# A two-layer decoder on 8 Trainium2 cores: cross attention with keys on partitions instead of queries

## The chip, the cores and the metric

The kernel runs on the 8 cores of one Trainium2 chip. Every core handles 64 of the 512 sequence positions of each of 4 batch entries (256 rows) and its own copy of 4 more rows that layer 0 needs; the cores don't talk to each other. The metric is the device time of the slowest core in microseconds (us). Engines in the profile: PE is TensorE, DVE is VectorE, ACT is ScalarE, POOL is GpSimd, SP issues the transfers.

## What is computed

Two decoder layers, each with pre-norm self attention, cross attention and a mixture of experts. Only cross attention is touched. Cut to it, per layer:

```python
q = norm(x) @ W_q                      # x: (4, 512, 256); layer 0: 8 heads of 64, layer 1: 16 heads of 64
k, v = ctx @ W_k, ctx @ W_v            # ctx: (4, 1601, 192), the same for both layers
s = (q @ k.T) * 64 ** -0.5             # (4, heads, 512, 1601); layer 0 masks keys by mask_BxS2
x = x + softmax(s) @ v @ W_o + b_o
```

The kernel never forms `k` or `v`: it multiplies `W_k` into the queries, so that scores are (queries with 192 columns) times the context, and multiplies the weighted sums of the context (192 columns) by `W_v` afterwards. Products are made near float32 accuracy out of `fp32r` operands, each split in a rounded high part and the low rest: high times high, high times low and low times high.

## The kernel before

Stages follow each other with a barrier of all engines between them. Per layer: `norm`, `cross_queries` (queries turned into the 192-column form, split into high and low), `cross_blocks` (scores, softmax, weighted sums), `cross_output`. A pass takes 8 heads, so layer 0 has one pass and layer 1 two (`halves`), each with its own `cross_queries`, `cross_blocks` and `cross_output`.

`cross_blocks` works on blocks of 128 queries (2 heads of one batch entry, 64 positions each), `NJ` blocks per batch entry: 4, and in layer 0 a fifth with 8 rows for the extra positions. That is 20 + 16 + 16 = 52 blocks. **Queries lie on partitions.** Per block:

- TensorE, `scores` (L968): 4 chunks of 402 keys, 5 matmuls each, into PSUM banks 0 to 3. Weights are the queries, the 402 moving columns the keys.
- VectorE, `least` (L1109): the smallest negated score of each row, read straight from PSUM. ScalarE (L1073): the exponential of the four banks into `PR`, with the row's bound as its bias and the row's sum as a by-product.
- TensorE, `turn` (L983): 13 transposes of `PR`, so that keys come onto partitions. ScalarE, `lift` (L1043): the rounded high part `TH` from PSUM. VectorE, `lower` (L1104): the low part `TL` = PSUM minus `TH`.
- TensorE, `values` (L997, L998): 13 tiles of keys, `TH` with 384 columns (context high and low) and `TL` with 192.
- `US` (L1151), two transposes back (L1005), `UT` split, six matmuls by `W_v` (L1017), two copies to `OT`.

The context of the next batch entry is brought in ahead: SP loads it, ScalarE makes the high part (`split_high`), GpSimd the low part (`split_low`, L702, L705, L714) in pieces of up to 1,608 columns.

Each engine runs its own list in the order written; semaphores join them. In step `n` TensorE does the scores of block `n` with the transposes of block `n - 1` between them, then the values of `n - 1`.

Of the kernel before, what the change touches and what calls it, by code (L numbers as in the profile page):

```python
# [42 lines left out]
NH = (KT + 1) // 2  # L43


def rows_of(kt):
    return min(P, S2 - kt * P)


def raw(ap):  # L50
    return ap.bitcast(F32)


class Core:
# [540 lines left out]
    def cross(self, layer, halves, tiles, after=None, finish=None):  # L595

        extra = layer == 0  # L600
        with self.room() as sb:
            g = self.g = {}
            for n in ("A", "BL", "CM", "DM"):
                g[n] = sb(n, [P, 2, KP], F32R)
            g["NA"] = sb("NA", [P, 2, KT, 2 * CC], F32R)
            g["raw_in"] = sb("raw_in", [P, 2, KP])
            g["mask"] = sb("mask", [DH + 1, KP], U8)
            for n in ("QA", "QL", "QC", "QD"):
                g[n] = sb(n, [P, B, PAIRS, P], F32R)
                g[n + "0"] = sb(n + "0", [P, B, HG], F32R)  # L610
            g["WV"] = sb("WV", [P, 2, 2, HG * DH], F32R)
            g["OT"] = sb("OT", [P, PAIRS, ALL])
            g["WO"], g["BO"] = sb("WO", [P, PAIRS, C]), sb("BO", [P, C])
            W3 = [P, CK, (TT + 1) * P]
            HT = sb("HH", W3, F32R), sb("HL", W3, F32R)
            for half in range(halves):
                with self.room() as sb2:
                    WQR, WKR = sb2("WQR", [P, CK, HG * DH]), sb2("WKR", [P, PAIRS, C])

                    def ahead(sp):  # L620
                        self.load_queries(sp, layer, half, WQR, WKR)
                        if half == 0:
                            self.load_first(sp, layer)

                    if half == 0:
                        with self.room() as sb3:
                            self.norm(tiles, HT[0], sb3("Hn", [P, TT + 1, C]), ahead, HT[1])
                    else:
                        self.cross_output(layer, extra, ahead)
                    self.cross_queries(layer, half, HT, extra, WQR, WKR)  # L630
                last = half + 1 == halves
                self.cross_blocks(layer, extra, B if last else B + 1, after if last else None)
# [1030 lines left out]
```

## Time and profile before

| what | value |
|---|---|
| time, median of 3 runs | 1027.28 us (1026.48 to 1030.46) |
| span of the profiled execution, slowest core (4) | 1025.1 us, the page gives no other time for it |
| spans of the eight cores | 1010.3 to 1025.1 us |
| PE busy | 823.7 us (80%) |
| DVE busy | 542.2 us (53%) |
| ACT busy | 475.0 us (46%) |
| POOL busy | 267.0 us (26%) |
| mean granted TensorE clock, core 4 | 0.886 of 2.4 GHz |

The profile is of one execution on core 4. Its span is 2.2 us under the median of the runs. Busy time is a mean over stages with different limits, so the sections below read it stage by stage.

### The profile page before, as it was taken

The page shows a single profiled execution, that of the slowest core. Times are in us where ns is not written, and L with a number is a line of the kernel's source. Part 1 is how long each engine was busy: PE and PEld are TensorE (multiplying, and loading weights), DVE is VectorE, ACT ScalarE, POOL GpSimd, SP SyncE. Part 2 cuts the span into 40 slices and gives each one's busy share as a digit, 9 for nine tenths or more (in the row PEclk, how much of TensorE's full clock was granted, in tenths as well). Part 3 has the DMA queues.
Part 4 walks back from the last instruction along what each step waited for, and adds up shares of the span by engine and source line. Part 5 has one row for each costly group of instructions (what it writes and reads, how often), then busy time and mean ns, then how long its engine had stood idle before and what let it go on. Part 6 is the DMA issues. An engine that isn't in the chain of part 4 may idle for free. (4 is left out here: it accounts for less than half of the span.)

```text
span 1025.1 us, 14095 instructions; the slowest of 8 cores (1010.3 to 1025.1 us)
## 1 busy us (share of the span) xinstructions
PE 823.7 (80%) x4962; PEld 738.2 (72%) x4962; DVE 542.2 (53%) x1307; ACT 475.0 (46%) x958; POOL 267.0 (26%) x157
## 2 busy tenths in 40 slices
PE   2677777895489999999645359999996699999967
PEld 2666666674388888888533359999995699999955
DVE  5558767753535454554356435454553555555544
ACT  3354444531655555534210356656553465565430
POOL 0835233320632323100030245224230043241000
PEclk9889888897679999999777569999997699999986
DMA  7022544321532111000030432122111321210220
GB/s 216 1 57 82 151 141 119 113 73 45 173 112 69 51 65 51 1 1 1 2 123 1 146 115 86 57 89 81 35 51 44 103 83 60 88 51 16 68 82 11
DMA packets 42575, 74.71 MB, mean 73 GB/s; under 512 B 3781, under 2 KB 31946, under 8 KB 42506
## 3 DMA queue, kind: packets, MB, share of 16 engines
q1 hardware_dynamic: 42506, 73.81, 23.0%
q8 instruction: 41, 0.67, 0.3%
q14 instruction: 28, 0.23, 0.1%
HBM read 69.34 MB, written 4.46 MB: 72 GB/s over the span
## 5 line engine op out<-in xcount | busy, mean ns | idle before, releaser
L997 PE MATMUL banks<-NA,TH 128*128 128x384 f32 (+2 forms) x676 | 201.9, 365 | 0.0
L1104 DVE TENSOR_TENSOR TL<-banks,TH 128x512 fp32r<-128x512 f32 (+1 forms) x208 | 114.9, 553 | 115.8 <-ACT TH L1043 115.6
L1043 ACT ACTIVATE TH<-banks 128x512 fp32r<-128x512 f32 (+1 forms) x208 | 101.5, 490 | 151.1 <-PE banks L983 150.5
L998 PE MATMUL banks<-NA,TL 128*128 128x192 f32 (+2 forms) x676 | 170.8, 253 | 0.0
L1073 ACT ACTIVATE PR<-banks,mneg 128x804 f32<-128x804 f32 (+1 forms) x104 | 95.9, 927 | 82.1 <-DVE mneg L1144 82.1
L997 PEld LDWEIGHTS banks<-NA,TH 128*128 128x128 f32 (+2 forms) x676 | 122.7, 182 | 6.8 <-issue 1.1
L998 PEld LDWEIGHTS banks<-NA,TL 128*128 128x128 f32 (+2 forms) x676 | 124.8, 185 | 0.2
L1109 DVE TENSOR_REDUCE mx<-banks 128x2 f32<-128x804 f32 (+1 forms) x104 | 102.4, 985 | 27.9 <-PE banks L968 27.7
L968 PE MATMUL banks<-DM,QD 65*128 65x402 f32 (+1 forms) x208 | 92.4, 444 | 23.4 <-PEq L97 16.4
L983 PE MATMUL banks<-ident,PR 128*128 128x128 f32 (+2 forms) x676 | 107.2, 272 | 3.3 <-DVE UT L1156 2.5
L983 PEld LDWEIGHTS banks<-ident,PR 128*128 128x128 f32 (+2 forms) x676 | 84.2, 142 | 15.6 <-issue 7.4
L1151 DVE SCALAR_TENSOR_TENSOR US<-banks,rec,UL 128x192 f32<-128x192 f32 (+1 forms) x52 | 21.7, 417 | 136.5 <-ACT UL L1082 136.5
L714 POOL TENSOR_TENSOR NA<-raw_in,NA 128x1344 fp32r<-128x1344 f32 (+1 forms) x20 | 57.7, 2883 | 118.9 <-ACT NA L693 118.9
L702 POOL TENSOR_TENSOR BL<-raw_in,A 128x1608 fp32r<-128x1608 f32 x10 | 36.2, 3622 | 180.0 <-ACT A L686 180.0
L968 PE MATMUL banks<-A,QA 128*128 128x402 f32 (+1 forms) x208 | 75.4, 362 | 0.0
L968 PE MATMUL banks<-A,QL 128*128 128x402 f32 (+1 forms) x208 | 74.8, 360 | 0.0
L968 PE MATMUL banks<-BL,QA 128*128 128x402 f32 (+1 forms) x208 | 74.5, 358 | 0.0
L968 PE MATMUL banks<-CM,QC 128*128 128x402 f32 (+1 forms) x208 | 74.4, 358 | 0.0
L438 PE MATMUL banks<-SS,FS 128*128 128x256 f32 x384 | 62.5, 320 | 14.5 <-DVE SS L529 14.5
L438 PEld LDWEIGHTS banks<-SS,FS 128*128 128x128 f32 x384 | 56.3, 222 | 16.5 <-issue 16.5
L1017 PE MATMUL banks<-UT,WV 64*128 64x128 f32 (+3 forms) x312 | 53.3, 291 | 17.9 <-DVE TL L1104 10.8
L1017 PEld LDWEIGHTS banks<-UT,WV 64*128 64x128 f32 (+1 forms) x312 | 43.9, 193 | 31.2 <-issue 19.9
(253 smaller groups left out, 1579.6 us busy)
## 6 DMA issues: line engine op xcount, KB each, us to landing
raw_in<-in_ctxA SPq DMA_DIRECT2D x12, 804.0 KB, 4.8
raw_in<-in_ctxC SPq DMA_DIRECT2D x12, 804.0 KB, 4.4
first<-in_w_in SPq DMA_DIRECT2D x16, 512.0 KB, 6.4
second<-in_w_out1T SPq DMA_DIRECT2D x16, 512.0 KB, 7.4
raw_in<-in_ctxN SPq DMA_DIRECT2D x12, 672.0 KB, 4.0
raw_in<-in_ctxN SPq DMA_DIRECT2D x12, 576.0 KB, 3.7
we<-wep SPq DMA_DIRECT2D x16, 256.0 KB, 8.0
NA<-we SPq DMA_DIRECT2D x16, 256.0 KB, 4.6
```

Of the source, the lines that this page charges most:

```text
L438: last = pe.matmul(J[:, m * C:(m + 1) * C], FS[:, h % 2, u, k, m * P:(m + 1) * P], SS[:, h % 2, v, k, :], start=(i == 0 and m == 0 and k = ...
L702: ins = pool.tensor_tensor(g["BL"][:, s, :], x[:, 0, :], raw(g["A"][:, s, :]), ALU.subtract)
L714: ins = pool.tensor_tensor(low, src, raw(high), ALU.subtract)
L968: last = pe.matmul(bank[c][0:r, 0:CH], x, k, start=(i == 0), stop=(i == len(parts) - 1))
L983: last = pe.transpose(J[0:k, o:o + r], PR[0:r, n % 2, t * P:t * P + k], ident[0:r, 0:r])
L997: pe.matmul(J[0:r, 0:2 * CC], TH[0:k, t * r:(t + 1) * r], NA[0:k, b % 2, t, :], start=(t == 0), stop=False)
L998: last = pe.matmul(J[0:r, 0:CC], TL[0:k, t * r:(t + 1) * r], NA[0:k, b % 2, t, 0:CC], start=False, stop=(t == KT - 1))
L1017: last = pe.matmul(J[:, i * r:(i + 1) * r], WV[0:rr, u, k, p * P:(p + 1) * P], U[0:rr, v, k, :], start=(m == 0), stop=(m == len(products) ...
L1043: act.activation(TH[0:k, t0 * r:t1 * r], TB[i % 2][0:k, 0:(t1 - t0) * r], ACT.Copy).then_inc(high, 1)
L1073: act.activation(PR[0:r, n % 2, 2 * hf * CH:2 * (hf + 1) * CH].rearrange("p (c k) -> p c k", c=2), SBK[0:r, 2 * hf:2 * hf + 2, 0:CH], ACT. ...
L1104: dve.tensor_tensor(TL[0:k, t0 * r:t1 * r], TB[i % 2][0:k, 0:(t1 - t0) * r], raw(TH[0:k, t0 * r:t1 * r]), ALU.subtract).then_inc(low, 1)
L1109: dve.tensor_reduce(mx[0:r, n % 2, 2 * hf:2 * hf + 2], SBK[0:r, 2 * hf:2 * hf + 2, 0:CH], AX.X, ALU.min).then_inc(mx_done, 1)
```

## The change

`cross_blocks` is written anew with **keys on partitions**. A unit is 256 queries (4 heads of one batch entry; the last unit of a batch entry in layer 0 has 8 more columns): 8 units in layer 0, 16 in layer 1, which is done in one pass now. The 1,601 keys go in 7 chunks of two 128-key tiles (the last has 65 keys), so there are 56 + 112 steps. Scores come out with keys on partitions, which takes the 13 transposes per block away. In return the maximum over keys runs across partitions: VectorE takes a running maximum of the chunks (`most`), TensorE transposes it, VectorE reduces it, TensorE spreads it back over the partitions, VectorE copies it to `MB`. A ring of 10 chunks `SX` in SBUF holds the scores meanwhile (`SLAG` 8 steps); then VectorE subtracts `MB` in place (`lessen`), ScalarE takes one exponential in place, VectorE copies it to the rounded `TH` and subtracts for `TL` (`lower`). The sums of the exponentials come out of the matmul as one more column (`NW` = 386). The division moves to GpSimd (`scale`). Context pieces are now made chunk by chunk (`keys_low`, `context_low`).

```diff
+SLAG, VLAG = 8, 10
+SRING, THR, TLR = 10, 3, 2
...
+        pool.tensor_tensor(g["BL"][:, i, 0:w], x[:, 0, 0:w], raw(g["AC"][:, i, 0, 0:w]), ALU.subtract).then_inc(done, 1)
+        pool.wait_ge(done, 2 * n + 1)
+        pool.tensor_tensor(g["AC"][DH:P, i, 1, 0:w], x[DH:P, 1, 0:w], raw(g["AC"][DH:P, i, 1, 0:w]), ALU.subtract).then_inc(done, 1)
...
+                    pool.tensor_scalar(US[0:r, x, 0:CC], UR[0:r, x, :], rec[0:r, x:x + 1], None, ALU.mult)
+                    pool.tensor_scalar(US[0:r, x, CC:2 * P], UR[0:r, x, P:CC], rec[0:r, x:x + 1], None, ALU.mult).then_inc(us_ready, 1)
...
             @block.tensor
+                        parts = [(AC[:, i, 0, at], 0), (AC[:, i, 0, at], 1), (BL[:, i, at], 0), (AC[:, i, 1, at], 2), (AC[:, i, 1, at], 3)]
+                        for n, (keys, x) in enumerate(parts):
+                            last = pe.matmul(banks[0:m, 2 * (k % 2) + j, 0:width(u)], keys, Q[:, b, x, cols], start=(n == 0), stop=(n == len(parts) - 1))
...
-                        last = pe.transpose(J[0:k, o:o + r], PR[0:r, n % 2, t * P:t * P + k], ident[0:r, 0:r])
...
             @block.scalar
-                            act.activation(PR[0:r, n % 2, 2 * hf * CH:2 * (hf + 1) * CH].rearrange("p (c k) -> p c k", c=2),
-                                           SBK[0:r, 2 * hf:2 * hf + 2, 0:CH], ACT.Exp, bias=mneg[0:r, n % 2:n % 2 + 1], scale=-1.0,
+                        last = act.activation(SX[0:m, k % SRING, 0:n, 0:w], banks[0:m, 2 * (k % 2):2 * (k % 2) + n, 0:w], ACT.Copy)
...
+                    act.wait_ge(sub_done, k + 1)
+                    act.activation(SX[0:m, k % SRING, 0:n, 0:w], SX[0:m, k % SRING, 0:n, 0:w], ACT.Exp).then_inc(exped, 1)
...
+                    if 0 <= k - SLAG < S:
+                        exponential(k - SLAG)
+                    if k < S:
+                        evacuate(k)
...
             @block.vector
-                    dve.tensor_tensor(TL[0:k, t0 * r:t1 * r], TB[i % 2][0:k, 0:(t1 - t0) * r], raw(TH[0:k, t0 * r:t1 * r]), ALU.subtract).then_inc(low, 1)
...
+                        ins = dve.tensor_tensor(MX[0:m, 0:n, 0:w], MX[0:m, 0:n, 0:w], SX[0:m, k % SRING, 0:n, 0:w], ALU.max)
...
+                    x = SX[0:m, k % SRING, 0:n, 0:w]
+                    dve.tensor_tensor(x, x, MB[0:m, 0:w].unsqueeze(1).to_broadcast([m, n, w]), ALU.subtract).then_inc(sub_done, 1)
...
+                    dve.tensor_copy(TH[0:m, k % THR, 0:n, 0:w], SX[0:m, k % SRING, 0:n, 0:w]).then_inc(th_done, 1)
+                    dve.wait_ge(th_done, k + 1)
+                    dve.tensor_tensor(TL[0:m, k % TLR, 0:n, 0:w], SX[0:m, k % SRING, 0:n, 0:w], raw(TH[0:m, k % THR, 0:n, 0:w]), ALU.subtract).then_inc(tl_done, 1)
...
+                    if 0 <= k - SLAG < S:
+                        lessen(k - SLAG)
+                    if 0 <= k - SLAG - 1 < S:
+                        lower(k - SLAG - 1)
+                    if k < S:
+                        most(k)
```

VectorE's list in the middle of a pass, before: the rest of one block (here `banks` is PSUM, every other name is in SBUF).

```order
L1104 TENSOR_TENSOR TL<-banks,TH 128x512
L1109 TENSOR_REDUCE mx<-banks 128x2
L1104 TENSOR_TENSOR TL<-banks,TH 128x512
L1117 COPY OT<-banks 64x64
L1118 COPY OT<-banks 64x64
L1104 TENSOR_TENSOR TL<-banks,TH 128x512
L1109 TENSOR_REDUCE mx<-banks 128x2
L1144 TENSOR_REDUCE mneg<-mx 128x1
L1104 TENSOR_TENSOR TL<-banks,TH 65x128
L1151 SCALAR_TENSOR_TENSOR US<-banks,rec,UL 128x192
```

The same engine after, in layer 1, in the step where a unit's weighted sums are complete and the one ahead of it.

```order
L1141 TENSOR_TENSOR SX<-SX,MB 128x512
L1149 CAST TH<-SX 128x512
L1151 TENSOR_TENSOR TL<-SX,TH 128x512
L1128 TENSOR_TENSOR MX<-MX,SX 128x512
L1190 RECIPROCAL rec<-banks 128x1
L1191 TENSOR_TENSOR UR<-banks,UL 128x192
L1190 RECIPROCAL rec<-banks 128x1
L1191 TENSOR_TENSOR UR<-banks,UL 128x192
L1141 TENSOR_TENSOR SX<-SX,MB 128x512
L1149 CAST TH<-SX 128x512
L1151 TENSOR_TENSOR TL<-SX,TH 128x512
L1128 TENSOR_TENSOR MX<-MX,SX 128x512
```

Nearly every instruction of VectorE read one operand from PSUM; now a step's four large ones read SBUF alone, three of them with two SBUF inputs.

GpSimd's list in layer 0's pass, before: one batch entry's context.

```order
L702 TENSOR_TENSOR BL<-raw_in,A 128x1608
L705 TENSOR_TENSOR CM<-raw_in,CM 64x1608
```

GpSimd after, in the same pass, around the end of a unit.

```order
L949 TENSOR_SCALAR US<-UR,rec 8x192
L950 TENSOR_SCALAR US<-UR,rec 8x64
L668 TENSOR_TENSOR BL<-RA,AC 128x256
L670 TENSOR_TENSOR AC<-RA,AC 64x256
L683 TENSOR_TENSOR NA<-RN,NA 128x192
L668 TENSOR_TENSOR BL<-RA,AC 128x256
L670 TENSOR_TENSOR AC<-RA,AC 64x256
```

A few long instructions per batch entry have become 21 short ones per batch entry, and two more per block.

## Rows read from the trace of the kernel before

**Rows 1.** Windows: length, busy us of PE, PEld, DVE, ACT, POOL; granted clock, DMA.

```profile
283.00:503.00 220.00, 209.50 (x1340) 185.05 (x1340) 104.58 (x280) 108.45 (x236) 43.79 (x15) 0.96 0.13 41
603.00:789.00 186.00, 172.10 (x1080) 162.79 (x1081) 91.63 (x232) 104.64 (x205) 52.55 (x20) 0.95 0.21 66
810.00:991.00 181.00, 169.06 (x1072) 159.87 (x1072) 89.36 (x225) 95.47 (x194) 39.40 (x15) 0.96 0.19 61
789.00:810.00 21.00, 13.19 (x90) 12.39 (x88) 11.68 (x27) 9.07 (x24) 1.86 (x2) 0.74 0.28 87
55.00:245.00 190.00, 145.32 (x822) 124.06 (x820) 125.72 (x217) 84.11 (x148) 59.95 (x49) 0.86 0.34 102
```

**Rows 2.** Timeline of TensorE inside layer 1's first pass: start, us, instructions.

```profile
617.82 0.60 PE L983 MATMUL banks<-ident,PR 128*128 128x128 f32 x4
618.18 0.43 PE L968 MATMUL banks<-DM,QD 65*128 65x402 f32 x1
618.44 0.35 PE L968 MATMUL banks<-A,QA 128*128 128x402 f32 x1
618.63 0.34 PE L968 MATMUL banks<-A,QL 128*128 128x402 f32 x1
...
619.54 0.36 PE L997 MATMUL banks<-NA,TH 128*128 128x384 f32 x1
...
619.84 0.36 PE L997 MATMUL banks<-NA,TH 128*128 128x384 f32 x1
```

**Rows 3.** Timeline of TensorE: 256-column matmuls at full and at half clock.

```profile
41.92 0.40 PE L265 MATMUL banks<-W,HH 128*128 128x256 f32 x2
42.16 0.28 PE L265 MATMUL banks<-W,HL 128*128 128x256 f32 x1
...
217.27 2.90 PE L438 MATMUL banks<-SS,FS 128*128 128x256 f32 x12 [0.56 <-DVE SS L529]
```

**Rows 4.** Timeline of VectorE: two back-to-back instructions with both inputs in SBUF.

```profile
275.56 0.67 DVE L870 TENSOR_TENSOR WV<-OT,WV 128x512 fp32r<-128x512 f32 x1
276.16 0.67 DVE L871 TENSOR_TENSOR WV<-OT,WV 64x512 fp32r<-64x512 f32 x1
```

**Rows 5.** Timeline of VectorE and GpSimd in the self-attention stage.

```profile
94.38 1.22 DVE L535 TENSOR_SCALAR PR<-PR,sums 128x512 f32<-128x512 f32 x1
95.28 2.52 POOL L367 TENSOR_TENSOR FS<-first,FS 128x1024 fp32r<-128x1024 f32 x1
95.53 3.36 DVE L529 TENSOR_TENSOR SS<-second,SS 128x1024 fp32r<-128x1024 f32 x1
...
105.60 0.49 DVE L535 TENSOR_SCALAR PR<-PR,sums 128x512 f32<-128x512 f32 x1
...
106.00 1.22 DVE L529 TENSOR_TENSOR SS<-second,SS 128x1024 fp32r<-128x1024 f32 x1
```

**Rows 6.** Timeline: GpSimd, ScalarE and VectorE in `cross_blocks`, layer 1.

```profile
679.19 2.66 POOL L714 TENSOR_TENSOR NA<-raw_in,NA 128x1152 fp32r<-128x1152 f32 x1 [7.56 <-ACT NA L693]
...
680.12 0.60 ACT L1043 ACTIVATE TH<-banks 128x512 fp32r<-128x512 f32 x1 [1.07 <-PE banks L983]
...
680.75 0.69 DVE L1104 TENSOR_TENSOR TL<-banks,TH 128x512 fp32r<-128x512 f32 x1 [1.51 <-ACT TH L1043]
```

**Rows 7.** Groups by shape, ScalarE and VectorE: busy us, mean ns of one.

```profile
L1104 DVE TENSOR_TENSOR TL<-banks,TH 128x512 fp32r<-128x512 f32 x144 | 99.0, 687 | 110.6 <-ACT TH L1043 110.4
...
L507 ACT ACTIVATE PR<-banks,mneg 128x512 f32<-128x512 f32 x33 | 22.6, 685 | 29.6 <-DVE mneg L563 29.6
...
L1151 DVE SCALAR_TENSOR_TENSOR US<-banks,rec,UL 128x192 f32<-128x192 f32 x48 | 20.0, 418 | 123.2 <-ACT UL L1082 123.2
```

**Rows 8.** Groups by shape and one timeline row, GpSimd.

```profile
L714 POOL TENSOR_TENSOR NA<-raw_in,NA 128x1152 fp32r<-128x1152 f32 x10 | 26.7, 2673 | 66.8 <-ACT NA L693 66.8
...
L781 POOL TENSOR_TENSOR X<-X,BO 128x256 f32<-128x256 f32 x5 | 3.5, 725 | 0.2
...
532.93 0.92 POOL L1282 TENSOR_SCALAR wo<-wo,alpha 128x256 f32<-128x256 f32 x1
```

More of the change, by code:

```diff
@@ L593, in _, with cross @@
                     dve.tensor_tensor(X[0:n, t, :], bank[t][0:n, 0:C], X[0:n, t, :], ALU.add).then_inc(x_done, 1)
-    def cross(self, layer, halves, tiles, after=None, finish=None):
+    def cross(self, layer, tiles, after=None, finish=None):
         extra = layer == 0
+        NP = 4 if extra else 8
+        QW = NP * P + (2 * NP if extra else 0)
         with self.room() as sb:
             g = self.g = {}
[L603 to L632, printed above, removed]
-            self.cross_output(layer, extra, None if after is None else lambda sp: after(sp, 1))
@@ L787, in _ @@
+                pool.wait_ge(bo_in, 16)
+                for t in range(tiles):
+                    pool.tensor_tensor(X[:, t, :], X[:, t, :], g["BO"][:, :], ALU.add).then_inc(x_based, 1)
+                for q in range(NCH):
+                    pool.wait_ge(n_high, q + 1)
+                    self.context_low(pool, q, n_low)
             @block.tensor
@@ new lines, in _ @@
+                for k in range(STEPS):
+                    u, i = unit_of(k - VLAG - NCH)
+                    if i == 0 and 0 <= u < NU2:
+                        for j in range(blocks(u)):
+                            scale(u, j)
+                    if k in keys_at:
+                        q = keys_at[k]
+                        pool.wait_ge(k_high, q - NCH + 1)
+                        self.keys_low(pool, q, k_low, q - NCH)
+                    if k in context_at:
+                        q = context_at[k]
+                        pool.wait_ge(n_high, q - NCH + 1)
+                        self.context_low(pool, q, n_low)
@@ new lines, in values @@
+                def values(k):
+                    u, i = unit_of(k)
+                    b = u // NG
+                    pe.wait_ge(tl_done, k + 1)
+                    if b >= 1 and u % NG == 0:
+                        pe.wait_ge(n_low, NCH * (b - 1) + i + 1)
+                    for j in range(tiles_of(i)):
+                        t = 2 * i + j
+                        m = rows_of(t)
+                        for n in range(blocks(u)):
+                            if i == 0 and j == 0 and u >= 1:
+                                old = block_index(u - 1, n) if n < 2 else block_index(u - NG, n)
+                                if old >= 0:
+                                    pe.wait_ge(u_added, old + 1)
+                            r = rows(n)
+                            q = slice(n * P, n * P + r)
+                            J = bank[4 + n]
+                            pe.matmul(J[0:r, 0:NW], TH[0:m, k % THR, j, q], NA[0:m, t, :], start=(t == 0), stop=False)
+                            last = pe.matmul(J[0:r, 0:CC + 2], TL[0:m, k % TLR, j, q], NA[0:m, t, 0:CC + 2], start=False, stop=(t == KT - 1))
+                    last.then_inc(v_ready, 1)
@@ L1557, in run @@
         W3 = [P, CK, (TT + 1) * P]
-        self.cross(0, 1, own)
+        self.cross(0, own)
         with self.room() as sb:
```

811 lines of the change are left out of this document (409 added, 402 removed).

## The prediction

> **What bounds the kernel now.** I read the windows first. The three `cross_blocks` stages take 220, 186 and 181 us [rows 1], together 587 us of the span of 1025.1 us. In them TensorE is busy 209.5, 172.1 and 169.1 us, 94% of the time, at a granted clock of 0.95 to 0.96, while VectorE is at about half. So TensorE is the bound there, and nothing else is worth much. The 32 blocks of layer 1 take 367 us, 22.9 us for two, the four batch entries of layer 0 55 us each (five blocks).
>
> Then the timeline of TensorE inside a block, since the mean length of a matmul in a pipeline says little: what counts is start to start. A matmul of 402 columns costs 0.19 us, four transposes 0.36 us, a pair of `values` matmuls (384 and 192 columns) 0.30 us [rows 2]. For two blocks that is 40 x 0.19, and 8 x 0.08 more for the slower masked one (0.26 us), = 8.2 us of scores, 26 x 0.09 = 2.3 us of transposes, 26 x 0.30 = 7.8 us of values, the rest small ones.
>
> **TensorE after.** A unit is two such blocks. Scores are 13 tiles x 5 matmuls of 256 columns. Two of these take 0.24 us at the full clock [rows 3], so 65 x 0.12 = 7.8 us. Values stay 26 pairs, 7.8 us. The transposes go; 8 small ones (0.7 us) and 10 matmuls by `W_v` (0.12 us each, an estimate between a transpose and 256 columns) stay. Sum 17.5 us a unit against 22.9 us. Were TensorE still the bound, 24 units would give about 5 us each, over 100 us in all. It is not.
>
> **VectorE after.** The work that TensorE loses comes back on VectorE, with 28 large instructions per unit where two blocks had 12. Two back-to-back 128x512 subtractions out of SBUF start 0.60 us apart and last 0.67 us [rows 4]. The copy to `TH` isn't in the trace: the nearest row is a 128x512 one-input instruction from SBUF to SBUF, 0.49 us [rows 5]; at worst it costs the 0.67 us of a two-input one. I take 0.49 us, since it is one-input, and 0.04 us for the wait behind it. Per unit: 17 full instructions (6 `lessen`, 6 for `TL`, 5 `most`) x 0.60 = 10.2, 6 copies x 0.53 = 3.2, five half ones (the chunk of one tile and the last maximum) about 0.35 each = 1.8, the reduction and copy of the maximum 0.8, two reciprocals and additions 0.9 (a 192-column one lasts 0.42 us [rows 7]), four subtractions for `UT` 1.0, four small copies 0.8. Sum 18.7 us, already more than TensorE's 17.5.
>
> On top come waits. In each step VectorE and ScalarE form a ring, because ScalarE takes the exponential of chunk k-8 ahead of the evacuation of chunk k: `lessen` 0.67, exponential 0.69 (the PSUM one [rows 7]; its in-place form isn't shown), evacuation 0.60 (as L1043 [rows 6]), `most` 0.60. The two on ScalarE overlap a little, each hand-over costs 0.03 us [rows 6], so the ring is about 2.5 us where VectorE's own work is 2.35 us. Per unit four such steps lose 0.15 each, the step with the new unit's maximum 0.45 for the spread and 0.7 for the ring. With that a unit is 20.5 us. In layer 0 the evacuation is two instructions (0.1 us a step) and there is one spare PSUM bank instead of two, so VectorE waits 1 us for the first projection: 22 us, and 23.5 us with the 8 columns.
>
> Without anything else: layer 1, 16 x 20.5 + 11 (eight steps of 1.3 us ahead, 6 us behind, less 5 for last steps without `most`) = 339 us; layer 0, 4 x (22 + 23.5) + 11 = 193 us. Sum 532 us, against 587 us: a gain of 55 us.
>
> **What takes it back: the port.** In the self-attention stage a VectorE subtraction with two SBUF inputs lasts 1.22 us alone, but 3.36 us when it starts while GpSimd is in a subtraction: GpSimd's ends at 97.80, and 1.1 us later VectorE's is done. The one-input instruction goes from 0.49 to 1.22 us in the same way, and GpSimd's next then starts at 95.28 and lasts 2.52 us [rows 5]. They don't share, they take turns. A subtraction that reads PSUM isn't touched: 0.69 us in the middle of a GpSimd one [rows 6], against a mean of 0.687 [rows 7]. That is why GpSimd was free until now in `cross_blocks`, and isn't afterwards: of VectorE's 2.35 us per step all are SBUF to SBUF.
>
> The Trainium skill, SBUF — State Buffer, § Who interferes with whom, says the same as a rule: the second read port is an exclusive lock for a whole instruction, for two SBUF inputs and for two-port modes. By that rule at its fullest all of GpSimd's work would be added to VectorE's.
>
> GpSimd's work in the new stages: a 256-column subtraction 0.73 us; 384 columns about 1.0 us, between that and 2.67 us for 1152; a multiplication by a per-row factor 0.92 us for 256 columns [rows 8], so about 0.75 and 0.45 us for 192 and 64. Per batch entry 12 x 0.73 + 2 x 0.35 + 6 x 1.0 + 0.6 = 16 us, six times = 97 us; `scale` 52 x 1.2 = 62 us. Sum 159 us. Nothing of it costs if it falls into VectorE's waits or its PSUM instructions, all of it if never. VectorE waits about 0.15 us a step, so a 0.73 us turn costs some 0.58; the second `scale` of a unit meets `lessen` in full, the first is half under the additions. That gives 12.7 us per batch entry (76 us) and 1.9 us a unit plus the small ones (49 us): **125 us**.
>
> **TensorE's clock.** TensorE would be busy 17.5 us of some 26 us, 67%. In the stage from 55 to 245 us it is busy 76% and the granted clock is 0.86 [rows 1]. At the lower level (1.2 GHz) 12 matmuls of 256 columns take 2.90 us, 0.21 us each [rows 3], and a whole step some 4.3 us, longer than VectorE's. Such stretches lose time while they last. I take 20 us; 0 to 60.
>
> **Outside.** Layer 1's second pass loses its own output and query stage, 21 us [rows 1]; the longer query stage for 16 heads takes back about 12 us, the longer output 3, the finer context pieces on GpSimd in layer 0's query stage 2. Net -4 us.
>
> **Sum.** 532 + 125 + 20 = 677 against 587: +90, less 4: +86 on the profiled execution's 1025.1 us = 1111 us. The runs' median is 2 us above that span: **1113 us**, slower by 8%. Ends: with 0 for port and clock 968 us; with all 159, clock 60 and the copy at 0.67 us (144 x 0.15 = some 20 us) about 1210 us.
>
> **Rivals.**
> - *GpSimd's turns are hidden and the transposes' gain stays (faster).* VectorE has a unit's 3.5 us of PSUM work and 1.8 us of waits, GpSimd 2.4 us of `scale` per unit and 97 us of context work spread over all steps. For it: GpSimd isn't needed soon, so it can be late. Against: it takes a free port at once, as in [rows 5], and VectorE's next then waits. Time 968 to 1020 us. It decides as soon as port and clock together cost less than 59 us, 37% of GpSimd's 159. Chance 0.20.
> - *TensorE's clock falls for half of the time or more (slower still).* Steps are then TensorE's, 4.3 us; a unit at 1.2 GHz is about 31 us. At half of 24 units that is 60 us above my sum: 1150 to 1200 us. For it: waits of several us in the context phases. Against: a slowed TensorE is busy all the time, and in 55 to 245 us it came back each time. Chance 0.12.
> - *Gain and loss cancel.* Port and clock cost 54 to 64 us. Chance 0.04.
> - *My forecast*, turns mostly paid by VectorE: 0.64, with its own range of 1045 to 1160 us.
>
> **How the numbers follow.** A difference under 0.5% (5 us) can't be told from none here. Faster has the first rival, 0.20; same 0.04; slower the rest, 0.76. The range leaves out the lower part of the first rival (0.12) and the top of the second (0.07): 1005 to 1185 us.
>
> **What the profile after would show.** VectorE the busiest engine of the stages, over 85%, and TensorE at 65 to 75% with a lower clock than 0.95; TensorE's `values` waiting for `TL`. `lessen` and `most` at 0.67 us when GpSimd is idle and 1.2 to 1.6 us in steps where L668, L670 or L683 run; GpSimd's short ones stretched likewise. Layer 1's stage about 420 us, layer 0's about 255 us. Steps without GpSimd at 2.5 us. I am wrong if those instructions keep 0.67 us beside GpSimd, if the plain step isn't 2.5 us but that of TensorE, or if VectorE waits for the spread maximum for much longer than 0.5 us per unit. The Trainium skill, VectorE: DVE Perf Modes, § The perf-mode tier table, has fp32 `tensor_copy` at twice the rate in SBUF and `tensor_tensor` at the plain one, which the 0.49 and 0.67 us agree with; an L1149 of 0.67 us would refute the former.

## The result, and the profile after

The changed kernel takes 1075.94 us (median of 4 runs, 1075.33 to 1076.59); the kernel before took 1028.87 us (1026.48 to 1033.78) beside it. The ratio is 1.0441, 95% interval 1.0395 to 1.0487: slower by 4.4%. I had predicted 1113 us, slower by 8%, with a range of 1005 to 1185 us. The direction and the range held. The working did not hold as well: two terms of my sum were wrong by 42 and 78 us, in opposite directions, and the experiments show which. So part of the good number is luck. In some executions of a kernel the cores of one die show a lower granted clock and take longer (in one version below 0.78 against 0.87, and 1065.9 against 1041.5 us); the ratios leave such executions out, the medians given beside them don't.

The page after, its first part (busy time, share of the span, instructions). The profiled execution's own time was 1076.59 us.

```profile
span 1075.0 us, 14594 instructions; the slowest of 8 cores (1064.2 to 1075.0 us)
PE 780.1 (73%) x4858; PEld 699.3 (65%) x4858; DVE 757.5 (70%) x1609; ACT 430.1 (40%) x921; POOL 335.9 (31%) x366
```

Windows of the same kernel, columns as in [rows 1]: the whole `cross_blocks` of layer 0, that of layer 1, then single units, from one `lessen` of a unit's first chunk to the next unit's: a plain unit of layer 1, one with new keys, and a wide one (264 columns) with new keys of layer 0.

```profile
290.80:532.50 241.70, 185.80 (x1220) 167.86 (x1220) 178.43 (x364) 103.12 (x243) 90.89 (x103) 0.90 0.14 42
655.10:1036.50 381.40, 317.85 (x2160) 300.24 (x2160) 320.66 (x672) 157.16 (x331) 105.35 (x127) 0.92 0.13 39
686.60:707.70 21.10, 18.35 (x137) 17.25 (x137) 18.95 (x42) 8.49 (x18) 3.17 (x4) 1.00 0.00 1
707.70:733.40 25.70, 19.50 (x138) 18.73 (x137) 22.55 (x43) 11.81 (x25) 14.40 (x18) 0.93 0.22 66
354.20:386.30 32.10, 23.13 (x147) 21.30 (x145) 24.91 (x47) 14.98 (x36) 19.93 (x24) 0.84 0.20 55
```

From the first to the last working instruction the stages of `cross_blocks` took 218.8, 181.5 and 179.3 us before, 579.6 us together. (The windows of [rows 1], from which I took 587 us, reach a little over the stages' ends.) Now they take 241.7 + 381.4 = 623.1 us, 43.5 us more. All else took 1025.1 - 579.6 = 445.5 us before and takes 1075.0 - 623.1 = 451.9 us, 6.4 us more. TensorE was busy 94 to 96% of these stages, counted from their exact ends, now 77 and 83%; VectorE rose from about half to 74 and 84%. In the plain unit VectorE is busy 18.95 of 21.1 us. The bound has moved to VectorE, as predicted.

A plain step of layer 1, in the stage's first unit, where nothing but the four large instructions of VectorE and the two of ScalarE is done:

```profile
671.38 0.68 DVE L1141 TENSOR_TENSOR SX<-SX,MB 128x512 f32<-128x512 f32 x1
...
672.10 0.63 ACT L1067 ACTIVATE SX<-SX 128x512 f32<-128x512 f32 x1 [1.36 <-DVE SX L1141]
...
672.63 0.58 ACT L1060 ACTIVATE SX<-banks 128x512 f32<-128x512 f32 x1
...
673.24 0.69 DVE L1128 TENSOR_TENSOR MX<-MX,SX 128x512 f32<-128x512 f32 x1
673.85 0.68 DVE L1141 TENSOR_TENSOR SX<-SX,MB 128x512 f32<-128x512 f32 x1
```

From one `lessen` to the next it is 2.46 to 2.49 us, and `most` starts when the evacuation has ended (672.63 + 0.58 = 673.21). A later plain unit has only two such steps; the other five, which also hold the additions, the `UT` parts, the copies or the maximum, take 3.0 to 3.7 us, 21.1 us in all.

VectorE's groups by shape after: busy us, mean ns of one, idle before.

```profile
L1141 DVE TENSOR_TENSOR SX<-SX,MB 128x512 f32<-128x512 f32 x120 | 94.5, 788 | 2.4
L1151 DVE TENSOR_TENSOR TL<-SX,TH 128x512 fp32r<-128x512 f32 x120 | 88.2, 735 | 4.1
L1149 DVE CAST TH<-SX 128x512 fp32r<-128x512 f32 x120 | 61.3, 511 | 0.0
L1128 DVE TENSOR_TENSOR MX<-MX,SX 128x512 f32<-128x512 f32 x80 | 55.6, 695 | 14.2 <-ACT SX L1057 5.8 <-ACT SX L1060 2.7
```

The timeline of one step with new keys, layer 0: start, length, instruction, idle time before it.

```profile
313.94 0.73 POOL L668 TENSOR_TENSOR BL<-RA,AC 128x256 fp32r<-128x256 f32 x1 [1.49 <-ACT AC L661]
314.00 1.22 DVE L1141 TENSOR_TENSOR SX<-SX,MB 128x512 f32<-128x512 f32 x1
314.75 1.08 POOL L670 TENSOR_TENSOR AC<-RA,AC 64x256 fp32r<-64x256 f32 x1
315.14 0.97 DVE L1149 CAST TH<-SX 128x512 fp32r<-128x512 f32 x1
315.25 0.63 ACT L1067 ACTIVATE SX<-SX 128x512 f32<-128x512 f32 x1 [1.46 <-DVE SX L1141]
315.79 0.84 ACT L1057 ACTIVATE SX<-banks,mb 128x264 f32<-128x264 f32 x2
316.14 0.69 DVE L1151 TENSOR_TENSOR TL<-SX,TH 128x512 fp32r<-128x512 f32 x1
316.75 0.70 DVE L1128 TENSOR_TENSOR MX<-MX,SX 128x528 f32<-128x528 f32 x1
```

Here one sees the turns that [rows 5] promised. `lessen` starts just after GpSimd and ends at 315.22 instead of 314.69; GpSimd's next, started at 314.75, can't work until then and takes 1.08 us instead of the 0.72 us of the shortest L670 of this shape; the copy, which takes 0.42 us alone, then waits for GpSimd and takes 0.97. One also sees what I had not counted. The step's last VectorE instruction, `most`, could not have started before the evacuation's end (315.79 + 0.84 = 316.63) in any case, and this follows the exponential, which follows `lessen`. It started at 316.75, 0.12 us behind that. So most of what the copy lost lay in the shadow of that chain: of two lost stretches, 0.53 and 0.55 us, the step paid about one. It takes 3.37 us where a step without GpSimd takes 2.76 us: 0.61 us for two turns. I had priced them at 1.16.

GpSimd's order gives a wait that I had not foreseen. The timeline in a wide unit:

```profile
362.24 2.06 POOL L683 TENSOR_TENSOR NA<-RN,NA 128x384 fp32r<-128x384 f32 x1
364.27 1.74 POOL L949 TENSOR_SCALAR US<-UR,rec 128x192 f32<-128x192 f32 x1
366.00 0.44 POOL L950 TENSOR_SCALAR US<-UR,rec 128x64 f32<-128x64 f32 x1
...
366.58 0.66 PE L1026 MATMUL banks<-ident,US 128*128 128x128 f32 x2 [2.83 <-POOL US L950]
...
367.76 0.29 DVE L1169 TENSOR_TENSOR UT<-banks,UT 128x128 fp32r<-128x128 f32 x1 [2.30 <-ACT UT L1079]
```

The unit's result was added at 361.91, but GpSimd still had keys and context ahead of the division. TensorE idles 2.83 us for it, and VectorE then 2.30 us.

### The profile page after: what moved, and what is told of

It reads as the page before. It is cut to its first block and busy times, and to the rows that moved or that the text cites. A ratio compares the mean times of both kernels' runs of the same rounds, so it can differ in the third digit from the quotient of the medians.

```text
span 1075.0 us, 14594 instructions; the slowest of 8 cores (1064.2 to 1075.0 us)
## 1 busy us (share of the span) xinstructions
PE 780.1 (73%) x4858; PEld 699.3 (65%) x4858; DVE 757.5 (70%) x1609; ACT 430.1 (40%) x921; POOL 335.9 (31%) x366
## 5 line engine op out<-in xcount | busy, mean ns | idle before, releaser
L981 PE MATMUL banks<-Q,AC 128*128 128x256 f32 (+3 forms) x1248 | 234.2, 302 | 16.4 <-PEq L107 15.7
L1002 PE MATMUL banks<-NA,TH 128*128 128x386 f32 (+2 forms) x676 | 224.7, 385 | 29.5 <-DVE UR L1191 23.6
L1067 ACT ACTIVATE SX<-SX 128x512 f32<-128x512 f32 (+3 forms) x168 | 101.7, 605 | 297.5 <-DVE SX L1141 297.5
L981 PEld LDWEIGHTS banks<-Q,AC 128*128 128x128 f32 (+1 forms) x1248 | 191.6, 200 | 18.9 <-issue 16.2
L1003 PE MATMUL banks<-NA,TL 128*128 128x194 f32 (+2 forms) x676 | 177.0, 262 | 0.0
L1141 DVE TENSOR_TENSOR SX<-SX,MB 128x512 f32<-128x512 f32 (+3 forms) x168 | 128.3, 764 | 2.9
L1151 DVE TENSOR_TENSOR TL<-SX,TH 128x512 fp32r<-128x512 f32 (+3 forms) x168 | 115.3, 686 | 5.8
L981 PE MATMUL banks<-Q,BL 128*128 128x256 f32 (+3 forms) x312 | 92.4, 296 | 0.0
L1128 DVE TENSOR_TENSOR MX<-MX,SX 128x512 f32<-128x512 f32 (+2 forms) x120 | 79.7, 664 | 17.4 <-ACT SX L1057 8.7
L1149 DVE CAST TH<-SX 128x512 fp32r<-128x512 f32 (+3 forms) x168 | 78.8, 469 | 0.8 <-PE banks L1003 0.7
L1033 PE MATMUL banks<-UT,WV 128*128 128x128 f32 (+1 forms) x260 | 43.2, 304 | 14.7 <-DVE UT L1170 12.6
L1033 PEld LDWEIGHTS banks<-UT,WV 128*128 128x128 f32 x260 | 39.4, 225 | 19.5 <-DVE UT L1170 17.9
```

Of the source, the lines that this page charges most:

```text
L981: last = pe.matmul(banks[0:m, 2 * (k % 2) + j, 0:width(u)], keys, Q[:, b, x, cols], start=(n == 0), stop=(n == len(parts) - 1))
L1002: pe.matmul(J[0:r, 0:NW], TH[0:m, k % THR, j, q], NA[0:m, t, :], start=(t == 0), stop=False)
L1003: last = pe.matmul(J[0:r, 0:CC + 2], TL[0:m, k % TLR, j, q], NA[0:m, t, 0:CC + 2], start=False, stop=(t == KT - 1))
L1033: last = pe.matmul(J[:, x * n:(x + 1) * n], WV[:, v, h, cols], T[:, part, :], start=(m == 0), stop=(m == 4))
L1067: act.activation(SX[0:m, k % SRING, 0:n, 0:w], SX[0:m, k % SRING, 0:n, 0:w], ACT.Exp).then_inc(exped, 1)
L1128: ins = dve.tensor_tensor(MX[0:m, 0:n, 0:w], MX[0:m, 0:n, 0:w], SX[0:m, k % SRING, 0:n, 0:w], ALU.max)
```

## The experiments

Theories: (A) as on record, VectorE pays nearly every turn of GpSimd, and without them the kernel would be 55 us faster in these stages than before; (B) the turns cost about half of that, 64 us when worked out from the steps above, and the pace of everything else is set by VectorE and its chain with ScalarE; (C) TensorE at its lower clock sets part of the pace; (D) GpSimd's late results, not its turns, cost.

### Without GpSimd's low parts, without its division, without both

```
-        w = keys_of(i)
+        w = min(most, keys_of(i))
...
-        pool.tensor_tensor(g["NA"][:, 2 * i:2 * i + n, CC + 2:NW], g["RN"][:, q % RAWS, 0:n, :],
-                           raw(g["NA"][:, 2 * i:2 * i + n, 0:CC]), ALU.subtract).then_inc(done, 1)
+        pool.tensor_tensor(g["NA"][:, 2 * i:2 * i + n, CC + 2:CC + 2 + most], g["RN"][:, q % RAWS, 0:n, 0:most],
+                           raw(g["NA"][:, 2 * i:2 * i + n, 0:most]), ALU.subtract).then_inc(done, 1)
...
-                    pool.tensor_scalar(US[0:r, x, 0:CC], UR[0:r, x, :], rec[0:r, x:x + 1], None, ALU.mult)
+                    pool.tensor_scalar(US[0:r, x, 0:2], UR[0:r, x, 0:2], rec[0:r, x:x + 1], None, ALU.mult)
```

(`most` is 2 where `cross_blocks` calls them; the second multiplication is cut likewise.)

> Left out: GpSimd's subtractions that make the low parts of keys and context inside cross_blocks (batches 1 to 3) work on 2 columns instead of 64 to 384, so that they hardly take time; everything else, the waits too, stays. Theory of the prediction (VectorE pays nearly every turn of GpSimd): these turns cost 76 us, so 1076 - 76 = 1000 us. Theory from the steps after (a keys step in layer 0 costs 0.61 us more than a plain one, not 1.16; units with context work in layer 1 are 1.6 to 5.6 us longer than plain ones): 27 us in each layer, so about 1022 us, with VectorE at 0.69 us for every subtraction of 128x512. Rival (the turns fall into waits that the ring of ScalarE and VectorE leaves anyway): over 1060 us.

> Left out: the division of the block's result, GpSimd's two multiplications per block run on 2 columns instead of 192 and 64. Theory of the prediction: they cost 49 us, so 1027 us, and a plain unit of layer 1 falls from 21.1 to about 19.2 us. Theory from the steps after (a plain unit is 21.1 us although it holds four such instructions; most of them fall under the additions that read PSUM and under the ring): 10 us, so 1066 us, the unit 20.7 us. Rival (TensorE waits for the scaled result, most of all in layer 0 where GpSimd has context work ahead of it in its queue): more than 20 us, all of it in layer 0.

> Left out: both of GpSimd's kinds of work, the low parts and the division. This is the kernel without any turn of the port in cross_blocks. Theory of the prediction: 1076 - 125 = 951 us. Theory from the steps after: 54 + 10 = 64 us less, 1012 us, so still not clearly faster than 980, because VectorE's own instructions and the ring with ScalarE fill a unit of 20.5 us. If the two costs overlap (GpSimd's queue is late because of one and delays the other), the sum of the two single runs' gains is more than this one's; if each only counts once the other is gone, it is less.

Measured: 1035.99 us without the low parts (ratio to before 1.0049, 1.0031 to 1.0068), 1064.02 us without the division (1.0317, 1.0292 to 1.0342), 1029.38 us without both (0.9978, 0.9959 to 0.9996). So the low parts cost 40 us, the division 12 us, both together 46.6 us. Theory A, with 125 us, is off by the factor 2.7. Theory B had 54, 10 and 64 us: nearer, but too much for the low parts. The division costs 12 us while the low parts are there and 6.6 us (1035.99 - 1029.38) when they aren't. A difference of this size would fit theory D, but it isn't clear of the noise: each of the two has some 3 to 5 us on either side by the intervals.

The page's first lines, the two whole `cross_blocks` stages, and VectorE's groups without both:

```profile
span 1025.5 us, 14594 instructions; the slowest of 8 cores (1012.7 to 1025.5 us)
PE 761.4 (74%) x4858; PEld 682.7 (67%) x4858; DVE 717.9 (70%) x1609; ACT 427.9 (42%) x921; POOL 241.0 (24%) x366
...
291.00:511.20 220.20, 180.62 (x1220) 164.12 (x1220) 157.59 (x364) 102.59 (x243) 40.39 (x103) 0.92 0.16 46
634.10:988.30 354.20, 306.27 (x2160) 288.16 (x2160) 301.97 (x672) 155.47 (x331) 59.46 (x127) 0.96 0.15 42
...
L1151 DVE TENSOR_TENSOR TL<-SX,TH 128x512 fp32r<-128x512 f32 x120 | 83.1, 692 | 4.1
L1141 DVE TENSOR_TENSOR SX<-SX,MB 128x512 f32<-128x512 f32 x120 | 82.7, 690 | 2.4
L1128 DVE TENSOR_TENSOR MX<-MX,SX 128x512 f32<-128x512 f32 x80 | 55.5, 694 | 16.2 <-ACT SX L1057 6.2 <-ACT SX L1060 3.1
L1149 DVE CAST TH<-SX 128x512 fp32r<-128x512 f32 x120 | 50.3, 419 | 0.9 <-PE banks L1003 0.9
```

VectorE's busy time in the two stages falls from 178.43 + 320.66 = 499.1 us to 157.59 + 301.97 = 459.6 us with the same instructions: the turns stretched them by 39.5 us. `lessen` returns from 788 to 690 ns, the copy from 511 to 419, while `most`, which stands behind the wait for ScalarE, had 695 and has 694. The 39.5 us account for most of the 48.7 us between 623.1 and 574.4 us of stage time. The other 9.2 us are longer waits of VectorE (124.0 us in all, 114.8 without both). Those for ScalarE's part of `UT`, which stands behind the division, grew by 14 us, from 11.4 to 25.5, others became shorter. No run keeps the turns and makes GpSimd's results early, so how much of the 46.6 us is lateness (D) stays open.

The second number that matters is 574.4 us itself: with nothing but 2-column instructions left to GpSimd these stages take as long as before, 579.6 us. The gain of 55 us that I had put against the port isn't there. A plain unit takes 20.97 us here and 21.1 us with the division, so the division's turns in plain units cost 0.1 us a unit, where I had 1.9. The trace says why: GpSimd's first multiplication starts under the second addition, which reads PSUM, so that the `lessen` behind it takes 0.82 us instead of 0.69, and that step 3.25 us instead of 3.10.

### A turn by itself

```
+                    if not extra and k < S:
+                        pool.wait_ge(sc_ready, k + 1)
+                        pool.wait_ge(pad_set, k + 1)
+                        pool.tensor_tensor(PD[:, 2, :], PD[:, 0, :], PD[:, 1, :], ALU.subtract).then_inc(pad_set, 1)
```

> The whole computation; in layer 1's cross_blocks GpSimd also subtracts two idle 128x256 tiles once per step (112 times), a result nobody reads: port turns and nothing else, paced by the scores. Theory of the prediction (a turn of 0.73 us costs VectorE some 0.58 us): 112 x 0.58 = 65 us, about 1141 us, and a plain step of 3.1 us. Theory from the runs without GpSimd's work (about 108 large turns cost 40 us, 0.37 us each, and the eight large ones of scale in plain units nothing): a turn that falls on VectorE's wait for the exponential or on an instruction that reads PSUM is free; 112 x 0.2 to 0.37 = 22 to 41 us, 1098 to 1117 us. Rival (turns hidden by the ring): under 1085 us, the plain step still 2.5 us.

Measured: 1105.36 us (1.0745, 1.0719 to 1.077), 29.4 us more for 112 turns: 0.26 us each, in the range worked out from the runs without GpSimd's work. `cross_blocks` of layer 1 took 410.6 us against 381.4. The profile shows where a turn goes, here in a step in which GpSimd does nothing else:

```profile
691.81 0.42 DVE L1158 CAST TH<-SX 128x512 fp32r<-128x512 f32 x1
691.84 0.98 POOL L965 TENSOR_TENSOR PD<-PD 128x256 f32<-128x256 f32 x1 [1.61 <-PE banks L990]
691.93 0.63 ACT L1076 ACTIVATE SX<-SX 128x512 f32<-128x512 f32 x1 [1.36 <-DVE SX L1150]
692.26 1.11 DVE L1160 TENSOR_TENSOR TL<-SX,TH 128x512 fp32r<-128x512 f32 x1
692.46 0.58 ACT L1069 ACTIVATE SX<-banks 128x512 f32<-128x512 f32 x1
...
693.30 0.68 DVE L1137 TENSOR_TENSOR MX<-MX,SX 128x512 f32<-128x512 f32 x1
```

GpSimd waits for the one-input copy (0.98 us, not 0.74), and the subtraction behind it waits for GpSimd, 1.11 us instead of 0.69. But `most` would have had to wait for the evacuation until 693.04 anyway, and starts 0.26 us behind that. The mean hides a spread: in the stage's first unit some steps keep their 2.48 us and others take 3.34 us. The copy has one input in SBUF and still excludes GpSimd; the Trainium skill, SBUF — State Buffer, § Who interferes with whom, counts two-port modes of VectorE among what takes the lock, and the 0.98 us agree.

### TensorE and its clock

```
+                    for j in range(2):
+                        m = rows_of(2 * i)
+                        pe.matmul(banks[0:m, 2 * (k % 2), 0:width(u)], AC[:, i, 0, 0:m], Q[:, b, j, cols], start=(j == 0), stop=(j == 1))
```

> The whole computation; ahead of each chunk's scores TensorE does two further matmuls of 256 columns (264 in the wide units) into the same PSUM bank, which the scores then overwrite: 336 matmuls of 0.12 us at the full clock, 40 us of TensorE work. Theory (VectorE and its ring with ScalarE set the pace, TensorE has 3.5 us to spare in a unit of 21.0 us and needs 1.7 us more): under 5 us more, most of it in the drained steps at the ends and in layer 0, 1076 to 1083 us. Rival (TensorE with its lower clock sets the pace of the units): 20 to 40 us more, over 1096 us. Rival (a TensorE that waits less keeps its clock): no loss or a gain, with a granted clock above the 0.86 of the kernel after.

Measured: 1074.79 us (1.0452, 1.0424 to 1.048), which can't be told from the kernel after (1.0441), for some 40 us more of TensorE's work. The whole stages and one plain unit:

```profile
292.40:531.30 238.90, 191.70 (x1332) 175.47 (x1332) 178.43 (x364) 103.18 (x243) 90.93 (x103) 0.93 0.15 42
656.10:1034.60 378.50, 329.72 (x2384) 314.17 (x2384) 319.68 (x672) 156.28 (x331) 105.37 (x127) 0.96 0.14 40
689.00:710.10 21.10, 19.72 (x151) 18.90 (x151) 18.94 (x42) 8.49 (x18) 3.17 (x4) 1.00 0.00 1
```

The plain unit has 14 matmuls more and takes the same 21.10 us. That unit had the full clock before as well. The units with new keys did not, and take 25.7 to 26.8 us, as in the kernel after (25.7 to 26.7). The granted clock of the two stages rises from 0.90 and 0.92 to 0.93 and 0.96, and by the mean of the eight cores they become 1 and 2 us shorter. Theory C is gone: neither TensorE nor its clock sets the pace of the units, and of my 20 us for the clock this run finds some 3.

### The chain through ScalarE

Two edits, alone and together. The first is an order on ScalarE:

```
-                    if 0 <= k - SLAG < S:
-                        exponential(k - SLAG)
                     if k < S:
                         evacuate(k)
+                    if 0 <= k - SLAG < S:
+                        exponential(k - SLAG)
```

The second takes the copy from VectorE:

```
+                    if k >= THR:
+                        act.wait_ge(v_ready, k - THR + 1)
+                    act.activation(TH[0:m, k % THR, 0:n, 0:w], SX[0:m, k % SRING, 0:n, 0:w], ACT.Exp).then_inc(th_done, 1)
                     act.activation(SX[0:m, k % SRING, 0:n, 0:w], SX[0:m, k % SRING, 0:n, 0:w], ACT.Exp).then_inc(exped, 1)
...
-                    dve.tensor_copy(TH[0:m, k % THR, 0:n, 0:w], SX[0:m, k % SRING, 0:n, 0:w]).then_inc(th_done, 1)
                     dve.wait_ge(th_done, k + 1)
```

> The whole computation; on ScalarE the evacuation of chunk k is issued ahead of the exponential of chunk k-8, so that lessen, exponential, evacuation and most no longer form one chain within a step. Theory of the ring (as on record: 2.5 us where VectorE's own work is 2.35 us, in layer 0 2.76 us measured): a plain step becomes VectorE's own 2.35 us, 5 to 10% of the steps' time where GpSimd is idle, less elsewhere: about 1050 us. Rival (the ring's slack is where GpSimd's turns are hidden; without it VectorE pays them in full): no change, 1070 to 1080 us. Rival (TensorE at the lower clock for part of the time is next): 1060 to 1070 us with TensorE's waits gone.

> The whole computation; the high part comes from a second exponential on ScalarE (rounded on its way out) in place of VectorE's copy. VectorE has 0.45 us less per step and none of the copies' port turns. Theory of the ring (ScalarE's exponentials stand ahead of the evacuation in its order): lessen 0.69, two exponentials 1.26, evacuation 0.58, most 0.69 make a chain of 3.3 us per plain step where it was 2.48 us: slower, 0.6 us in some 140 steps, about 1140 us, although VectorE is relieved. Rival (VectorE's own work sets the pace): 0.42 us less per step, 1076 - 60 = about 1015 us.

> The whole computation; both edits: the high part by a second exponential on ScalarE, and the evacuation of chunk k ahead of the exponentials of chunk k-8. No chain through ScalarE within a step is left. VectorE has some 2.0 us per plain step, ScalarE 1.84 us, TensorE 2.5 us (17.5 us a unit). Theory of the ring: TensorE's 17.5 us and the waits at a unit's end give 19 to 20 us a unit instead of 21.0, so 1020 to 1040 us, and this is the fastest of the valid versions so far. Rival (GpSimd's turns and late low parts set the rest): as the swap alone, 1055 to 1065 us. Rival (ScalarE, with the context's high parts and the copies of the units' low sums, becomes the bound): over 1065 us.

Measured: the order alone 1059.11 us (1.0294, 1.0234 to 1.0353), between the theory of the ring and its rivals; the second exponential alone 1123.34 us (1.0929, 1.0898 to 1.0959), slower as the theory says, though by 47 us and not 64; both 1030.00 us (1.0014, 0.9996 to 1.0032), in the theory's range and not faster than the kernel before. So the same relief of VectorE costs 47 us under one order of ScalarE's two jobs and gains 29 us under the other. The step with both exponentials ahead of the evacuation shows the chain without a gap to hide in:

```profile
708.62 0.68 DVE L1144 TENSOR_TENSOR SX<-SX,MB 128x512 f32<-128x512 f32 x1
709.23 0.68 DVE L1153 TENSOR_TENSOR TL<-SX,TH 128x512 fp32r<-128x512 f32 x1
709.34 0.63 ACT L1069 ACTIVATE TH<-SX 128x512 fp32r<-128x512 f32 x1 [1.36 <-DVE SX L1144]
709.88 0.61 ACT L1070 ACTIVATE SX<-SX 128x512 f32<-128x512 f32 x1
710.40 0.58 ACT L1060 ACTIVATE SX<-banks 128x512 f32<-128x512 f32 x1
...
711.01 0.69 DVE L1131 TENSOR_TENSOR MX<-MX,SX 128x512 f32<-128x512 f32 x1 [1.10 <-ACT SX L1060]
```

From `lessen` over `most` to VectorE's next instruction, at 711.62, is 3.00 us (I expected 3.3; the instructions of ScalarE start 0.54 and 0.52 us apart, not 0.63), and VectorE idles 1.10 us in the middle of it. In the kernel after the same chain is the plain step of 2.48 us. With the order turned, plain steps are 2.27 us (layer 1's first unit) and 2.3 to 2.4 us (layer 0, 2.76 us after). Steps in which GpSimd works gain less, and some become longer, as 3.78 to 4.38 us and 3.44 to 3.95 us in layer 1; its units with new keys took 25.2 to 26.2 us, after 25.7 to 26.7. This fits that turns which the chain had hidden are now paid. It is read from steps: no run has the turned order without GpSimd's work.

### Versions that try to beat both

On top of the two edits together (1030 us) the division went from GpSimd to VectorE, to ScalarE, and to VectorE with the context's low parts as well. The first of these edits, behind the addition into `UR`, in place of GpSimd's two multiplications:

```
+                            dve.wait_ge(u_added, n + 1)
+                            dve.tensor_scalar(US[0:r, n % 3, 0:CC], UR[0:r, n % 3, :], rec[0:r, n % 3:n % 3 + 1], None, ALU.mult)
+                            dve.tensor_scalar(US[0:r, n % 3, CC:2 * P], UR[0:r, n % 3, P:CC], rec[0:r, n % 3:n % 3 + 1], None, ALU.mult).then_inc(us_ready, 1)
```

> The whole computation; the second exponential for the high part and the evacuation first, as in the version that measured 1030 us, and the division of a unit's result done by VectorE right behind its addition (two instructions of 192 and 64 columns per block) instead of GpSimd. Theory (in the wide units and those with new keys TensorE waits 2.3 and 2.8 us for US, which is late because GpSimd works through its queue under the port's turns; VectorE has some 3 us per unit to spare): 10 to 15 us less, 1015 to 1022 us. Rival (VectorE's longer block at the unit's end delays lessen and so the exponentials, 0.8 us in each of 24 units): no gain, 1028 to 1045 us.

> As the version before it, but the division on ScalarE, behind the evacuation of the step. Theory (what counts is that it leaves GpSimd's late queue and the port): 10 to 15 us less than 1030 us, 1015 to 1022 us. Rival (ScalarE, which with two exponentials works 12 to 18 us of a unit and has the context's high parts and the copies of the low sums in the same steps, delivers it as late as GpSimd did): 1025 to 1040 us.

> As the first, and the context's low parts (128x384) are subtracted by VectorE too, so that GpSimd keeps the keys' low parts alone. An instruction of VectorE on the same data takes 0.5 us against GpSimd's 0.94, and neither waits for the other's turn. Theory (GpSimd's turns cost about their overlap with VectorE, and GpSimd is late): a further 5 to 12 us, 1005 to 1015 us. Rival (VectorE waits in its order for ScalarE's high part of the context, and everything behind it with it): slower than the first, 1020 to 1040 us.

Measured: 1034.49 us (1.0046, 1.003 to 1.0061), 1034.76 us (1.0037, 1.0017 to 1.0056) and 1051.12 us (1.0122, 1.0097 to 1.0148; by the ratio about 1043 us). None beats the 1030 us (1.0014), and my first theory for each fell: the first is 3 to 5 us slower, the second can't be told from the 1030 us, the third is clearly slower. For the division on VectorE both things happen: the three units with new keys in layer 1 go from 24.5 to 25.2 us down to 23.3 to 23.4 us, but a plain unit goes from 19.3 to 19.9 us or more. Eleven others lose 0.2 to 1.6 us each, since everything behind the division on VectorE comes later.

### The query stage

```
+                    for x in range(2):
+                        pool.wait_ge(pad_set, 2 * q + x + 1)
+                        pool.tensor_tensor(PD[:, 2, :], PD[:, 0, :], PD[:, 1, :], ALU.subtract).then_inc(pad_set, 1)
```

> The whole computation, the kernel after; in both cross_queries stages GpSimd does two further subtractions of idle 128x256 tiles behind each chunk's low parts of the keys: 14 x 0.8 = 11 us of GpSimd per stage, nobody reads them. Theory (layer 0's stage of 32.8 us ends with GpSimd, which works without a pause from 268.9 to 289.9 us, and that is why it is 8.7 us longer than before; layer 1's of 43 us ends with TensorE and the taking of its results): about 11 us more in layer 0 and at most 4 in layer 1, 1087 to 1091 us. Rival (both stages end with VectorE's and ScalarE's conversions or with the weights' arrival, GpSimd hides): under 1080 us. Rival (the turns hit VectorE's conversions): 15 us or more in layer 1, over 1095 us.

Measured: 1093.99 us (1.0624, 1.06 to 1.0648), 18 us more. On the eight cores layer 0's stage took 41.5 to 43.8 us instead of 30.3 to 32.8, on the mean 12 us longer, about what GpSimd got to do; layer 1's took 44.7 to 50.0 us instead of 39.7 to 43.9, on the mean 5.6 us longer. The first is as the theory says, the second is a little over its 4 us and far from the rival's 15. GpSimd in the kernel after, layer 0's query stage, first and last subtraction of its chain:

```profile
268.90 0.73 POOL L668 TENSOR_TENSOR BL<-RA,AC 128x256 fp32r<-128x256 f32 x1 [9.16 <-ACT AC L661]
...
288.48 1.47 POOL L683 TENSOR_TENSOR NA<-RN,NA 128x384 fp32r<-128x384 f32 x2 [0.35 <-ACT NA L677]
```

It works almost without a pause from 268.9 to 289.95 us, and the stage ends with it and VectorE's last conversion at 289.9. Its few pauses behind 285 us, 0.15 to 0.61 us each, are for ScalarE's high parts. Before, the stage took 24.1 us, now 32.8.

## Why the prediction was right, and where it was wrong

**Bound after: VectorE.** Right. The plain unit has VectorE at 18.95 of 21.1 us; I had summed 18.7. TensorE has 18.35, I had 17.5, and 14 more matmuls in it cost nothing.

**The plain step.** Right: 2.48 us against 2.5, by the chain lessen, exponential, evacuation, most. A plain unit takes 21.1 us where I had 20.5. In layer 0 it is 2.76 us where I had 2.6; the two instructions of the evacuation take 0.84 us together.

**Prices of single instructions.** The copy takes 0.42 us alone (I had 0.49, at most 0.67), the two-input ones 0.69 us, start to start 0.60 as in [rows 4]. The Trainium skill, VectorE: DVE Perf Modes, § The perf-mode tier table, has `tensor_copy` of fp32 at twice the rate of `tensor_tensor`; 0.42 against 0.69 us, both with what an instruction costs by itself, agree with that. Beside GpSimd the instructions took 1.22 and 0.97 us, at the lower end of the 1.2 to 1.6 that I named and below it.

**The base without port, 532 us.** Wrong by 42 us: the kernel without GpSimd's work takes 220.2 us in layer 0 and 354.2 us in layer 1, where I had 193 and 339. The step that failed is the ends of the two stages (eight steps of 1.3 us ahead, 6 us behind, less 5). I gave each 11 us; from a stage's start to the first `lessen` and from the last `lessen` to the stage's end it is 13.6 + 20.2 us in layer 0 and 14.0 + 9.7 us in layer 1, 57.5 us in all where I had 22. Between them lie 186.4 and 330.5 us, where I had 182 and 328. Even these agree only in sum: middle units of layer 0 take 23.3 to 23.4 us and 26.1 to 27.6 us, not 22 and 23.5, and those of layer 1 21.0 to 21.9 us, not 20.5, while the first and the last unit are short (19.5 and 16.6 us, 17.7 and 14.7). Behind layer 0's last `lessen`, at 490.96, the last values are followed by a chain in which TensorE, ScalarE and VectorE wait for each other block by block. I had 6 us for all of this; the 20 small matmuls for the extra rows alone take 4.42 us. TensorE is busy 14.9 of the last 23 us, at a granted clock of 0.73.

The end of layer 0's stage in the kernel without GpSimd's work, columns as above, and those 20 matmuls:

```profile
489.00:512.00 23.00, 14.86 (x82) 12.68 (x80) 8.83 (x33) 2.76 (x8) 1.60 (x6) 0.73 0.00 1
...
505.39 4.42 PE L1033 MATMUL banks<-UT,WV 128*128 128x32 f32 x20 [0.82 <-DVE UT L1170]
```

**The length before, 587 us.** The stages are 579.6 us long; the windows had 7 us of other stages in them.

**The port, 125 us.** Wrong by 78 us, the largest miss. The mechanism is as predicted and visible, its size is 46.6 us. Two things failed. The step "VectorE waits about 0.15 us a step, so a 0.73 us turn costs some 0.58": a turn that falls on the copy or on the `TL` subtraction lies beside ScalarE's exponential and evacuation, on which `most` waits anyway, so that a turn costs 0.26 us (padded) to 0.30 us (0.61 for two in a step with new keys). And `scale`'s 49 us, for which I had let the second one of a unit meet `lessen` in full: it costs 12 us, or 6.6 us with the low parts gone.

**TensorE's clock, 20 us.** The clock did fall, to 0.90 and 0.92 in the two stages against 0.95 to 0.96 in [rows 1], and with it back at 0.93 and 0.96 the stages are only some 3 us shorter. At the end of layer 0's stage it is probably a part of what is lost: five `W_v` matmuls take 1.33 us there and 0.79 us earlier in the same stage. No run tests that alone.

**Outside, -4 us.** It was +6.4. Layer 1's saved pass gave 54.4 us (its two query and two output stages) against 52.7 us now, under 2 us where I had 6; layer 0's query stage grew by 8.7 us and not by 2, and its length follows GpSimd's work.

**The sum.** 42 - 78 - 20 + 10 (outside) + 7 (the length before) = -39, and 86 - 39 = 47 us, against 1075.0 - 1025.1 = 49.9 us measured; of the rest 2 us are that the port shows 48.7 us in the stages and 46.6 us in the times, the other 1 us is rounding.

**The signs I named.** `lessen` beside GpSimd at 1.22 us, the plain step and the lower clock came out. VectorE is busy 74 and 84% of the stages and not over 85%, TensorE 77 and 83% and not 65 to 75%. The stages are 241.7 and 381.4 us long and not 255 and 420, and TensorE waits under 6 us in all for `TL`.

**The rivals.** The first, "turns hidden, faster", said that it decides if port and clock together cost under 59 us. They cost 47, and the kernel was slower all the same. It was not that rival's condition which failed but the 55 us it counted on, the same 55 us as in my own sum. With the port at 47 us and the rest of my sum as it was, I would have forecast a time within 1% of before (532 + 47 + 20 against 587, less 4 outside: 8 us more). So that I had the direction rests on a port term almost three times too large, and the 37 us that are left of my error are small because two errors stood against each other. The second, TensorE at its lower clock, is refuted by the padded matmuls. "Gain and loss cancel" describes the kernel without GpSimd's work. So the statement that holds is: the change moves the bound from TensorE to VectorE at no gain (574 against 580 us), and what makes the kernel slower is GpSimd's work, 46.6 us, most of it by its turns as far as the 39.5 us of stretched instructions show; the longer query stage adds to that.

## What to carry to other kernels

Before counting what a relieved engine gives, write down the chain of the engine that takes over, step by step, and the filling and emptying of the pipeline at both ends of the stage from the depth of its lags; here the ends were 57.5 us where 22 had been put. Price a shared port by what stands behind the delayed instruction: a turn costs only as far as the next instruction on that engine would not have waited anyway, and where such a wait is removed (ScalarE's order here) look for turns that cost again. When work is moved from VectorE to ScalarE, look first at the order of ScalarE's jobs: the same edit cost 47 us with the exponentials ahead of the evacuation and gained 29 us behind it.
